# The feed-forward block of one audio layer: one tile of the second pass kept in PSUM, low parts of x stored as bytes

### What is the reference?

```python
def act_qdq(x):                      # the scale needs the maximum of the whole tensor
    scale = jnp.maximum(jnp.max(jnp.abs(x)) / 32767.0, 1e-12)
    return jnp.clip(jnp.round(x / scale), -32768.0, 32767.0) * scale
...
x    = act_qdq(layernorm(h))
up   = act_qdq(x @ dequant(w_up).T)            # 256 -> 768
gate = act_qdq(x @ dequant(w_gate).T)          # 256 -> 768
sig  = clip(round(sigmoid(gate) * 65536), 0, 65535) / 65536
gate = act_qdq(gate * sig)
o    = act_qdq(gate * up)
h    = h + o @ dequant(w_down).T               # 768 -> 256
```

### What does the change do?

One tile's up product is made once less: tile 20 is the last of the second pass, stays in its six PSUM banks, and ScalarE rounds it from there as the first of the third pass, which has 23 units of its own. The tiles' order becomes 21, 22, 23, 0 to 20 in the second pass and 20, 21, 22, 23, 18, 19, 0 to 17 in the third. Tiles 21 to 23 keep their gates in SBUF and their parts of x in the three slots. In the first pass ScalarE packs each low part of x into bytes, which are stored to DRAM; from unit 27 on they are loaded and widened by ScalarE, in place of the float copy and GpSimd's subtraction. One gate product of the second pass is moved behind the scale of up. The last two tiles of the third pass are multiplied and reduced in pairs of 128-row blocks, and the first piece of the down projection is rounded and split in two. The core of the diff:

```diff
-LOW_BY_VECTOR = 0, 1, NFT + 3, NFT + 5
+LOW_BY_VECTOR = 0, 1
 ROWS_RING = 4
 G_RING = 3
 LAG = 3
 NB = 8
-UNITS = 3 * NFT
+UNITS = 3 * NFT - 1
 KEPT = NFT - G_RING
+HELD = NFT - G_RING - 1
+LAST = NFT - 3 * G_RING
+GATES_HELD = [*range(NFT - G_RING, NFT)]
+UP_ORDER = [*GATES_HELD, *range(HELD + 1)]
+OUT_ORDER = [HELD, *GATES_HELD, *range(LAST + G_RING, HELD), *range(LAST + G_RING)]
+GATE_ORDER = [*GATES_HELD, HELD, *OUT_ORDER[G_RING + 1:]]
+DOWN_ORDER = [*range(LAST, NFT), *range(LAST)]
+LO_RING = 4
+FIRST_LO = NFT + G_RING
+WHOLE = NFT - 2
...
+        self.lo_in = self.x_full.rearrange("q c t -> q (c t)").bitcast(I8).rearrange("q (b c t) -> q b c t", b=LO_RING, c=CH)
+        self.lo_out = self.gi.rearrange("q b m t -> q (b m t)").bitcast(I8)[:, 0:2 * CH * FT].rearrange(
+            "q (b c t) -> q b c t", b=2, c=CH)
...
-                if m < UNITS:
-                    if m < NFT:
-                        act.wait_ge(int_ready, m + 1)
+                if m < NFT:
+                    act.wait_ge(int_ready, m + 1)
                     wait(act, done, HT * (m - SLOTS + 1))
                     if m in LOW_BY_VECTOR:
-                        act.activation(x_part[0][:, m % SLOTS], x_int[:, :, tokens(m % NFT)], ACT.Copy).then_inc(part_hi, 2)
+                        act.activation(x_part[0][:, m % SLOTS], x_int[:, :, tokens(m)], ACT.Copy).then_inc(part_hi, 2)
                         return
-                    act.activation(x_part[0][:, m % SLOTS], x_int[:, :, tokens(m % NFT)], ACT.Copy).then_inc(part_hi, 1)
+                    act.activation(x_part[0][:, m % SLOTS], x_int[:, :, tokens(m)], ACT.Copy).then_inc(part_hi, 1)
                     wait(act, part_ready, m)
-                    act.activation(x_full, x_int[:, :, tokens(m % NFT)], ACT.Copy).then_inc(part_hi, 1)
+                    act.activation(x_full, x_int[:, :, tokens(m)], ACT.Copy).then_inc(part_hi, 1)
+                elif FIRST_LO <= m < UNITS:
+                    r = m - FIRST_LO
+                    act.wait_ge(done, HT * (m - SLOTS + 1))
+                    act.activation(x_part[0][:, m % SLOTS], x_int[:, :, tokens(tile_of(m))], ACT.Copy).then_inc(part_ready, 1)
+                    act.wait_ge(lo_loaded[r % LO_RING], 16 * (r // LO_RING + 1))
+                    act.wait_ge(lo_made, NFT)
+                    act.activation(x_part[1][:, m % SLOTS], lo_in[:, r % LO_RING], ACT.Copy).then_inc(part_ready, 1)
+
+            def pack_low(n):
+
+                act.wait_ge(part_ready, n + 1)
+                wait(act, lo_stored[n % 2], 16 * (n // 2))
+                act.activation(lo_out[:, n % 2], x_part[1][:, n % SLOTS].bitcast(F32), ACT.Copy).then_inc(lo_made, 1)
...
@@ -1388,54 +1438,48 @@
             for n in range(NFT):
                 quantise(n + 3)
                 split(n + 2)
+                pack_low(n)
                 take_gate(n)
-            split(NFT + 2)
...
+            for i in range(2):
+                act.wait_ge(lo_stored[i], 16 * (NFT // 2))
             search_tiles(act, search_tile)
             for n in range(NFT - LAG):
                 gate_chain(n)
                 split(NFT + LAG + n + 2)
             gate_chain(NFT - LAG)
-            split(2 * NFT + 2)
             act.wait_ge(u_scales, 4)
             for n in range(NFT):
                 take_up(n)
                 if 0 < n + 1 < LAG:
                     gate_chain(NFT - LAG + n + 1)
-                split(2 * NFT + n + 3)
+                split(2 * NFT + n + 2)
...
-                if m in LOW_BY_VECTOR:
-                    return
                 pool.wait_ge(part_hi, 2 * m + 2)
                 wait(pool, part_ready, m)
                 wait(pool, done, HT * (m - SLOTS + 1))
+                wait(pool, lo_made, m - SLOTS + 1)
                 pool.tensor_tensor(x_part[1][:, m % SLOTS], x_full, x_part[0][:, m % SLOTS].bitcast(F32), ALU.subtract
                                    ).then_inc(part_ready, 1)
...
-            for m in range(NFT + 3):
+            for m in range(len(LOW_BY_VECTOR), NFT):
...
-            for m in range(NFT + 3, NFT + 5):
-                split(m)
...
-            for m in range(NFT + 5, 2 * NFT + 2):
-                split(m)
...
-            for m in range(2 * NFT + 2, UNITS):
-                split(m)
...
-            split_low(LOW_BY_VECTOR[2])
...
-            split_low(LOW_BY_VECTOR[3])
...
-                gate_product(n - LAG)
+                if n < NFT - 1:
+                    gate_product(n - LAG)
                 up_max(n, 2)
...
+            gate_product(NFT - 1 - LAG)
+            dve.wait_ge(si_ready, NFT - LAG)
...
-                dve.wait_ge(ui_taken, HT * n + HT)
                 wait(dve, o_max_ready, n - G_RING + 1)
...
-                dve.tensor_tensor(o[:, n % G_RING], gs_rows[:, n % G_RING], ui[:, n % 2], ALU.mult).then_inc(o_ready, 1)
-                dve.wait_ge(o_ready, n + 1)
-                dve.tensor_reduce(o_max[:, n:n + 1], o[:, n % G_RING].rearrange("q m t -> q (m t)"), AXX, ALU.max,
-                                  apply_absolute_value=True).then_inc(o_max_ready, 1)
-            dve.wait_ge(o_max_ready, NFT)
+                if n < WHOLE:
+                    dve.wait_ge(ui_taken, HT * n + HT)
+                    dve.tensor_tensor(o[:, n % G_RING], gs_rows[:, n % G_RING], ui[:, n % 2], ALU.mult).then_inc(o_ready, 1)
+                    dve.wait_ge(o_ready, n + 1)
+                    dve.tensor_reduce(o_max[:, n:n + 1], o[:, n % G_RING].rearrange("q m t -> q (m t)"), AXX, ALU.max,
+                                      apply_absolute_value=True).then_inc(o_max_ready, 1)
+                    continue
+                for i in range(HT // 2):
+                    k = (n - WHOLE) * (HT // 2) + i
+                    m2 = slice(2 * i, 2 * i + 2)
+                    dve.wait_ge(ui_taken, HT * n + 2 * i + 2)
+                    dve.tensor_tensor(o[:, n % G_RING, m2], gs_rows[:, n % G_RING, m2], ui[:, n % 2, m2], ALU.mult
+                                      ).then_inc(o_pair, 1)
+                    dve.wait_ge(o_pair, k + 1)
+                    dve.tensor_reduce(o_max[:, WHOLE + k:WHOLE + k + 1], o[:, n % G_RING, m2].rearrange("q m t -> q (m t)"),
+                                      AXX, ALU.max, apply_absolute_value=True).then_inc(o_pair_max, 1)
+            dve.wait_ge(o_max_ready, WHOLE)
+            dve.wait_ge(o_pair_max, (NFT - WHOLE) * (HT // 2))
             dve.tensor_reduce(o_row[:], o_max[:], AXX, ALU.max).then_inc(o_row_ready, 1)
...
+                past = k - NB
+                if past < 0:
+                    return
+                if past < HT * NFT:
+                    pe.wait_ge(g_taken, past // 2 * 2 + 2)
+                elif past < HT * (2 * NFT - 1):
+                    pe.wait_ge(u_taken, (past - HT * NFT) // 2 * 2 + 2)
+                else:
+                    pe.wait_ge(ui_taken, (past - HT * (2 * NFT - 1)) // 2 * 2 + 2)
...
-                pe.wait_ge(part_ready, m + 1)
+                pe.wait_ge(part_ready, parts(m))
...
-    ORDER = [*range(KEPT, NFT), *range(KEPT)]
-    BATCHES = [*range(KEPT * FT // N, B), *range(KEPT * FT // N)]
+    BATCHES = [*range(LAST * FT // N, B), *range(LAST * FT // N)]
...
-                    sp.wait_ge(oi_ready, 2 * (i - O_SLOTS + 1))
-                    sp.dma_start(o_tile(i), dram["o"][ORDER[i]:ORDER[i] + 1].rearrange("b q m t -> q (b m) t")
+                    sp.wait_ge(oi_ready, 2 * (i - O_SLOTS + 1) + 1)
+                    at = OUT_ORDER.index(DOWN_ORDER[i])
...
+                    if j >= OI_RING:
+                        act.wait_ge(lo_ready, pieces(j - OI_RING))
+                    if j == 0:
+                        for e in range(2):
+                            act.activation(oi[:, 0, :, e * TOK:(e + 1) * TOK], o_tile(0)[:, :, e * TOK:(e + 1) * TOK], ACT.Copy,
+                                           scale=f_4[:, 0:1]).then_inc(oi_ready, 1)
+                        return
                     act.activation(oi[:, j % OI_RING], o_tile(i)[:, :, j % 2 * HALF:(j % 2 + 1) * HALF], ACT.Copy,
...
-            for j in range(NH):
-                dve.wait_ge(oi_ready, j + 1)
+            for e in range(2):
+                cols = slice(e * TOK, (e + 1) * TOK)
+                dve.wait_ge(oi_ready, e + 1)
+                dve.tensor_copy(o_part[0][:, 0, :, cols], oi[:, 0, :, cols]).then_inc(hi_ready, 1)
+                dve.wait_ge(hi_ready, e + 1)
+                dve.tensor_tensor(o_part[1][:, 0, :, cols], oi[:, 0, :, cols], o_part[0][:, 0, :, cols].bitcast(F32),
+                                  ALU.subtract).then_inc(lo_ready, 1)
+            for j in range(1, NH):
...
-                pe.wait_ge(lo_ready, j + 1)
                 for e in range(2):
+                    pe.wait_ge(lo_ready, pieces(j) if j else e + 1)
```

(104 more changed lines are left out.)

### What did one profiled run look like?

The page is one execution under the profiler, slowest core; times in us unless marked ns, Lnnn a source line. Parts: engine busy times, 40 slices in busy tenths (PEclk is TensorE's granted clock), DMA queues, the critical chain, the costliest instruction groups (busy, mean ns, idle before and its releaser), DMA issues. The chain is left out here.

```text
span 2219.2 us, 28935 instructions
## 1 busy us (share of the span) xinstructions
PE 2145.4 (97%) x10868; PEld 1797.3 (81%) x10868; DVE 1734.5 (78%) x2408; ACT 968.5 (44%) x1215; POOL 843.9 (38%) x901
## 2 busy tenths in 40 slices
PE   7999999999999999899999998999999989997999
PEld 4777777777777777778888887788878868877999
DVE  7766666666666666789888887687789999997776
ACT  3211111111111111254655664777489986655554
POOL 2433333333333333346444443222223333214554
PEclk9999999999999999999999999999999999998999
DMA  4111111111111111312223223577557778768883
GB/s 139 54 42 42 42 43 42 42 42 42 42 42 42 42 42 36 106 63 84 85 84 99 90 77 114 195 255 252 233 196 278 279 274 292 284 229 315 308 300 107
DMA packets 88942, 298.35 MB, mean 134 GB/s; under 512 B 10562, under 2 KB 50754, under 8 KB 77282
## 3 DMA queue, kind: packets, MB, share of 16 engines
q1 hardware_dynamic: 88384, 296.22, 38.4%
q10 hardware_dynamic: 418, 0.26, 0.1%
HBM read 159.74 MB, written 136.70 MB: 134 GB/s over the span
## 5 line engine op out<-in xcount | busy, mean ns | idle before, releaser
L592 PE MATMUL bank<-conv_w,s_part 128*125 128x512 f32 x3840 | 894.8, 395 | 5.3 <-DVE s_part L542 4.7
L592 PEld LDWEIGHTS bank<-conv_w,s_part 128*125 128x125 f32 x3840 | 711.9, 185 | 188.1 <-DVE s_part L542 6.0
L1572 PE MATMUL ffn_pair<-x_part,gu_w 128*128 128x500 f32 x2592 | 593.3, 391 | 19.3 <-DVE x_part L1449 8.8
L1572 PEld LDWEIGHTS ffn_pair<-x_part,gu_w 128*128 128x128 f32 x2592 | 487.8, 189 | 124.8 <-DVE x_part L1449 9.2
L445 POOL TENSOR_TENSOR stream<-x_raw 128x252 f32<-128x252 f32 x320 | 220.8, 724 | 388.3 <-DVE s_part L542 352.2
L1421 POOL TENSOR_TENSOR x_part<-x_full,x_part 128x1000 fp32r<-128x1000 f32 x68 | 174.9, 2572 | 390.8 <-ACT x_full L1349 369.9
L396 ACT ACTIVATE s_part<-stream 128x1260 fp32r<-128x1260 f32 x64 | 80.4, 1257 | 419.4 <-PE bank L592 399.8
L542 DVE TENSOR_TENSOR s_part<-stream,s_part 128x1260 fp32r<-128x1260 f32 x64 | 94.2, 1472 | 193.3 <-ACT s_part L396 193.3
L1730 PE MATMUL down_bank<-down_w,o_part 128*125 128x256 f32 x1728 | 205.5, 281 | 14.5 <-DVE o_part L1718 14.5
L1730 PEld LDWEIGHTS down_bank<-down_w,o_part 128*125 128x125 f32 x1728 | 205.3, 187 | 14.9 <-DVE o_part L1718 14.9
L1011 PE MATMUL bank<-qkv_w,xnT 128*125 128x256 f32 (+1 forms) x1152 | 212.2, 342 | 2.5 <-issue 2.5
(11 more groups left out here) (183 smaller groups left out, 2794.4 us busy)
## 6 DMA issues: line engine op xcount, KB each, us to landing
g_dram<-g SPq DMA_DIRECT2D x24, 1500.0 KB, 5.8
g<-g_dram SPq DMA_DIRECT2D x24, 1500.0 KB, 6.4
o_dram<-g SPq DMA_DIRECT2D x21, 1500.0 KB, 5.9
x_raw<-in_xT SPq DMA_DIRECT2D x128, 187.5 KB, 2.5
h_dram<-h SPq DMA_DIRECT2D x64, 336.0 KB
h_rows<-h_dram SPq DMA_DIRECT2D x64, 336.0 KB
gs_dram<-gs SPq DMA_DIRECT2D x24, 750.0 KB, 4.0
gs_rows<-gs_dram SPq DMA_DIRECT2D x24, 750.0 KB, 7.4
```

The source lines that it names most:

```text
L592: mm = pe.matmul(conv_bank(s, i)[0:TOK], s_part[a_][:, c, ph, POS[i], grp:grp + TOK], conv_w[b_][:, w, POS[i]], start=(first and j == 0), ...
L1572: mm = pe.matmul(dst, gu_w[a_][:, c, w0:w0 + 128], parts[b_][:, c], start=(c == 0 and i == 0), stop=(c == CH - 1 and i == 2))
```

### How long did it take before?

| | |
|---|---|
| runs | 2216.2, 2219.1, 2220.1 us; median 2219.1 us |
| profiled execution | its own time 2221.0 us, its span 2219.2 us |
| busy share of the span | TensorE 97%, VectorE 78%, ScalarE 44%, GpSimd 38% |
| first pass (about 1.4 to 1.6 ms into the span) | L1572 matmuls, each 36 of them one unit |
| second and third pass | about 1.61 to 1.80 ms and 1.80 to 1.99 ms |
| down projection | from 2009 us to the end |
| up and gate matmuls (L1572) in all | 2592, busy 593.3 us |
| ScalarE: x_int, x_part, x_full, one pair of g | 1.12, 1.03, 1.03, 1.00 us each (mean) |
| VectorE: product o (L1560), its maximum (L1562) | 4.45 and 3.28 us each (mean), 24 of each |
| GpSimd: low part of x (L1421) | 2.57 us each (mean), 68 of them |

### What did the forecast say?

TensorE was taken to bound all three passes where the change acts. Terms of 8 + 0 + 6 + 1, and 1 us for transitions, gave 16 us less: 2203 us, range 2195 to 2212 us.

### What happened to the run time?

The kernel now needs 0.81% less time.

The changed kernel takes 2199.9 us (median of 4 runs, 2199.8 to 2202.0) against 2218.4 us before (4 runs): a ratio of 0.9919, 95% interval 0.9902 to 0.9937, or 18.5 us less.

A forecast was written before the change was run, and what follows sets the result against it.

The forecast's parts named there:

- One unit less: Third pass: one unit of 36 matmuls disappears, at 112 matmuls in 25 us; 8.0 us less.
- The turn between second and third pass: Start of third pass: old 8.5 us wait and 2.5 us of low clock about cancel against new stalls; 0 us.
- The first 5 us: Start of third pass: TensorE stalls 5 us, having two banks to bridge maximum, reduction, scale and first rounding.
- The end of the third pass: Before the down projection: TensorE's wait falls from 14.5 to 8.5 us through pairs and half first piece; 6 us less.
- The lowered clock at the start of the down projection: After the shortened wait at the end of the third pass: 1 us less of lowered clock.
- The transitions: 1 us less, added to the sum for transitions without further detail.
- The way to a slower kernel: First pass: TensorE waits for ScalarE's added copy in all 24 tiles, 25 us; held banks 8 more; 2236 us; slower 0.06.

### Why was the prediction right, and where its sizes were off?

The kernel was forecast at 2203 us and takes 2199.9. That TensorE bounds the three passes, and that the gain lies in one unit less and in shorter waits where passes meet, held. The sizes did not all hold: two terms were too small, by 8.1 us together, and two too large, by 3.0, so the forecast came within 3.1 us of the measured time partly because these errors offset each other. The figures of parts below are from the profiled executions, in which the changed kernel gained 20.8 us from the first matmul of the block to the first of the down projection; by the medians it gained 18.5.

- One unit less, 8 us: right, as what the 36 matmuls cost at 112 in 25 us. But a kept tile also holds six of eight banks. With the tile multiplied again and all else left, TensorE's waits between second and third pass fell from 5.7 to 0.9 us, and the stretch grew by only 3.0 us. So the most striking part of the change is worth 3 us net.
- The turn between second and third pass, where old and new waits were said to cancel: this step failed. The old side was priced well, at 8.5 us of waiting for GpSimd's low part and 2.5 us of lowered clock behind it (8.5 and 2.6 by the profile). The new waits were priced at "5 us here, and 5 more in the next two tiles"; they measured 1.4 and 4.3. The first 5 us fit a VectorE as late at the end of the second pass as before, but for the one gate product that was moved behind the scale of up. It is less late: its last maximum of up ended 1.3 us after the product that it reads, by the matmul counts, where before it ended 7.9 us after. With the gate product put back it was 4.5 us, the first wait 4.6 us, and the stretch 2.7 us longer; so the moved product gives 3.2 of these 6.6 us, and the rest was there without it, at the end of a second pass whose gate work began earlier. Against 5.7 us of new waits stand the 8.5 us of before and the 2.6 us of lowered clock, granted at 0.80 in the 25 us where it is now 1.00. The term was 5.5 us less, not 0.
- The end of the third pass, 6 us less: 4.0 measured. The step that failed is that a third of the 6.6 us of VectorE's work on the last tile would stay when it is multiplied and reduced in pairs of blocks. 4.5 us stay, from the last rounding to the last maximum, because one pair costs VectorE 2.3 us and it comes late to the last one; with whole tiles the wait before the down projection was 12.7 us against 10.5. Rounding and splitting the first piece of the down projection in halves gives the other 1.8 us (14.5 to 12.7); that is from the timelines, and was not tried alone.
- The lowered clock at the start of the down projection, 1 us: it gave nothing; from its first matmul to the end of the kernel it was 210.0 us and is 210.2.
- The transitions, 1 us: at the turn between first and second pass 1.9 us of waits went, and the matmuls up to the next turn are about 1.7 us quicker. Not seen in advance was the reason: reductions on GpSimd that came 8.5 and 7.3 us earlier.
- The way to a slower kernel, ScalarE's packing of the bytes in the first pass, feared at 25 us: it did not come about. ScalarE is busy 19.8 of 25 us there, 17.4 before, and TensorE still makes 112 matmuls.

The main cause of the gain, by what is left when the other parts are taken off, is that GpSimd no longer subtracts the low parts of x in the second and third pass, because they are kept as bytes: about 11 of the 20.8 us. Undone one at a time, the kept tile is worth 3.0 us, the moved gate product 2.7 and the pairs 2.0; the half first piece is 1.8 by the timelines. The 11 us are a remainder, and the parts act on each other, so this is no measurement of one thing: no run put the subtractions back into the changed kernel, and what loading the last three gates no longer costs was not tried alone. By the medians alone the three parts are 3.3, 5.3 and 4.6 us, which would leave under 4 us of 18.5; but in the profiled executions of these runs 1.7 to 2.7 us each lie ahead of the feed-forward block, in a part that no edit touches.

Three runs bear the cause out. Making a single one of the subtractions on VectorE in the kernel before, the one that came 13.2 us after GpSimd's reduction and had TensorE wait 8.5 us, took 3.4 us off its median (interval 1.1 to 5.3) and 7.2 us off the profiled stretch; with the 1.9 and 1.7 us of the first turn that is 10.8 us by the profile, close to the remainder. One subtraction of 0.19 us set ahead of the last reduction of the changed kernel put that off by 5.94 us, and TensorE's wait before the down projection grew by 6.2 us. And with GpSimd widening the bytes instead of ScalarE the stretch was only 0.7 us longer, so it was the subtraction that mattered, and not that GpSimd has work there.

The Trainium skill has a sentence for the 5.94 us: in "GPSIMD Engine Reference", section 2.1 (Instruction dispatch), the first call to a freshly loaded kernel pays a code load of about 6 us with no visible instruction. The trace agrees in size, 5.94 us in the kernel before and again behind the one added subtraction. That a code load fills this time is not shown: the profile's two queues for instructions carried 87 and 55 packets with the added subtraction, as without it.

### What carries over to other kernels?

Look for engines that stand idle on "issue" with their operands ready: the two instructions on either side may not go together, and taking away one kind can help although the engine, here at 38%, is mostly idle. Price a removed piece of work together with what it must hold (banks, buffers) until its input is known: here 8.0 us became 3.0. At the end of a pass, splitting the last pieces helps only by as much as the engine behind them is on time.

### What did the runs show of the hardware?

- GpSimd going over from a two-input subtraction to the reduction over partitions stood still for 5.94 us in two cases and for 8.3 us with its operand ready in one, which was 10.75 us after the subtraction; from a copy that widens bytes to the reduction there was no gap. At the second turn of the kernel before, the reduction came within 0.2 us of its operand, 7.5 us after the subtraction, so the changeover can be hidden in idle time; why 10.75 us did not hide it at the first turn is open. In the other direction, a subtraction began 13.2 us after a reduction with its operands ready, and in another place 7.8 us after one, as soon as its operand was there.
- VectorE's product of two SBUF tiles took 4572 ns on average beside GpSimd's subtractions, 3331 ns beside its byte copies and 3280 ns with GpSimd idle. The Trainium skill ("GPSIMD Engine Reference", section 8, Key points) says that GpSimd shares its SBUF interfaces with VectorE, with contention for VectorE's instructions with two SBUF inputs. The trace agrees for the subtraction, by 39%, and hardly for the copy, by 2%. That this slowed the kernel before is not shown.
- After the 8.5 us wait the granted clock was 0.50 for 5.3 us, and after a wait of 4.6 us a unit of 36 matmuls took 9.97 us at 0.83 instead of 8.40 at 1.00. Below that it was not regular: after waits of 1.9 to 2.4 us the next unit took 8.40 us in two runs and 9.83 and 9.97 us in two others. These slower units cost nothing where ScalarE's roundings set the pace: the unit and the wait behind it came to 10.3 us together, whether 8.40 and 1.92 or 9.97 and 0.35.
